# Layer-norm statistics of 16 of the 20 attention tiles: from VectorE's bn_stats to two passes of ScalarE with row sums

**Trace summary.** How to read it: one execution, slowest core, us unless ns; L and a number is a source line. 1 busy time by engine, 2 the same in 40 slices (tenths; PEclk the granted TensorE clock), 3 DMA queues, 4 the chain that set the end, 5 groups by cost and what they waited for, 6 DMA issues and landing times.

```text
span 1258.1 us, 17885 instructions; the slowest of 8 cores (1227.5 to 1258.1 us)
## 1 busy us (share of the span) xinstructions
PE 1040.5 (83%) x5112; PEld 492.1 (39%) x5112; DVE 632.2 (50%) x1486; ACT 508.4 (40%) x911; POOL 267.1 (21%) x324
## 2 busy tenths in 40 slices
PE   1775988898865699998999989999799577996884
PEld 0332434344322245543454434554344433443332
DVE  5889898986522214552155412554124443325554
ACT  6696555456322153343523435223312111224554
POOL 0001111100132322201222012121001314545551
PEclk9979998899987799999999999999899578998887
DMA  8856679983689999889973899627574947626641
GB/s 269 268 167 137 120 123 149 179 168 101 217 269 291 302 232 144 116 160 304 181 111 68 172 301 154 93 59 213 147 235 159 244 169 231 231 87 205 206 165 51
DMA packets 117724, 226.42 MB, mean 180 GB/s; under 512 B 11355, under 2 KB 55131, under 8 KB 117632
## 3 DMA queue, kind: packets, MB, share of 16 engines
q1 hardware_dynamic: 71456, 147.48, 39.1%
q0 software_dynamic: 46176, 77.81, 32.4%
HBM read 223.56 MB, written 71.96 MB: 235 GB/s over the span
## 4 chain that ended last, share of the span: by engine, by line
PE 48%; DMA 16%; DVE 12%; DVEq 9%; issue 6%; ACT 3%; another core or an unknown queue 2%; ACTq 2%; SPq 2%; POOL 1%; POOLq 0%
PE bank L605 33%; PE bank L819 9%; DMA wr<-wfr_b 6%; DMA x_hbm<-xr 4%; DMA vst<-Wfv 4%; DVEq L1118 3%; PE bank L688 2%; DVEq L1094 2%; DVEq L1128 1%; DVE xm_r L1106 1%; DMA wst<-Wk 1%; DVEq L1424 1%; DVE st L1092 1%; PE bank L792 1%
## 5 line engine op out<-in xcount | busy, mean ns | idle before, releaser
L605 PE MATMUL bank<-ym,wr 128*128 128x512 bf16 x1024 | 231.2, 383 | 38.5 <-DMA wr<-wfk_b 27.5
L605 PE MATMUL bank<-Wfv_s,kk 128*128 128x512 bf16 x1024 | 225.4, 379 | 0.0
L819 PE MATMUL bank<-Wxp,xgT 128*128 x704 | 174.3, 400 | 26.1 <-DVE rg L1419 12.1
L605 PEld LDWEIGHTS bank<-ym,wr 128*128 128x128 bf16 x1024 | 99.6, 99 | 162.3 <-issue 52.7
L605 PEld LDWEIGHTS bank<-Wfv_s,kk 128*128 128x128 bf16 x1024 | 100.1, 98 | 115.5
L1280 DVE TENSOR_TENSOR kk<-kk 128x512 bf16<-128x512 bf16 x128 | 63.0, 501 | 153.5 <-ACT kk L1014 152.2
L1014 ACT ACTIVATE kk<-bank 128x512 bf16<-128x512 f32 x128 | 75.9, 595 | 146.3 <-PE bank L605 144.8
L1306 DVE TENSOR_TENSOR bank<-bank,rr 128x512 f32<-128x512 f32 x32 | 22.4, 700 | 223.5 <-PE bank L605 221.4
L819 PEld LDWEIGHTS bank<-Wxp,xgT 128*128 128x128 bf16 x704 | 70.4, 102 | 113.1 <-issue 51.5
L1061 ACT COPY xgT<-bank 128x1024 bf16<-128x1024 bf16 x44 | 44.3, 1007 | 129.8 <-PE bank L792 91.2
L605 PE MATMUL bank<-wr,yn 128*128 128x512 bf16 x256 | 65.8, 419 | 24.5 <-DMA wr<-wfr_b 23.8
(11 more groups left out here) (189 smaller groups left out, 1432.9 us busy)
## 6 DMA issues: line engine op xcount, KB each, us to landing
wr<-wfk_b SPq DMA_DIRECT2D x16, 2048.0 KB, 14.7
vst<-Wfv SPq DMA_DIRECT2D x16, 1024.0 KB, 10.4
wexp_b<-WexpT POOLq DMA_DIRECT2D x64, 256.0 KB
Wxp<-wexp_b SPq DMA_DIRECT2D x7, 2048.0 KB, 15.4
xin<-x SPq DMA_DIRECT2D x16, 512.0 KB, 6.0
wfk_b<-Wfk POOLq DMA_DIRECT2D x32, 256.0 KB, 8.9
xr<-x SPq DMA_DIRECT2D x16, 512.0 KB, 5.7
x_hbm<-xr SPq DMA_DIRECT2D x16, 512.0 KB, 8.9
```

The lines of the kernel that those rows point to most:

```text
L605: m = e.matmul(out, lhs(kt), rhs(kt), start=(kt == 0), stop=(kt == n - 1))
L819: m = e.matmul(YB[YBI[t]][h][:], xgT[t % XTR][:, kt * 128:(kt + 1) * 128], Wxp[kt][:, bass.ds(start + h * C, C)], start=(i == 0), stop=(i ...
```

**Old kernel.**

| | before |
|---|---|
| median of 3 executions | 1263.32 us (1247.63 to 1286.62) |
| the profiled execution's own time | 1259.71 us |
| its span on the slowest core | 1258.1 us |
| PE, DVE, ACT, POOL busy | 83%, 50%, 40%, 21% |

**Task.**

```python
def _ln(x, g, b):
    m = x.mean(-1, keepdims=True)
    v = x.var(-1, keepdims=True)
    return (x - m) * jax.lax.rsqrt(v + LN_EPS) * g + b
...
xn = _ln(x, ln1_g, ln1_b)
xp = _shift(xn)
k = (xn * mix_k + xp * (1.0 - mix_k)) @ Wk
v = (xn * mix_v + xp * (1.0 - mix_v)) @ Wv
r = jax.nn.sigmoid((xn * mix_r + xp * (1.0 - mix_r)) @ Wr)
wkv = _wkv(k, v, time_decay, time_first)
x = x + r * wkv @ Wo
yn = _ln(x, ln2_g, ln2_b)
yp = _shift(yn)
kk = jnp.square(jax.nn.relu((0.5 * yn + 0.5 * yp) @ Wfk))
rr = jax.nn.sigmoid(yn @ Wfr)
return x + rr * (kk @ Wfv)
```

**Patch.** For tiles 4 to 19 ScalarE makes the statistics itself. One pass sums the row (its full-size result goes to z as scratch), a small instruction makes the negative mean, a second pass squares the row less its mean and sums that, and another small instruction makes the variance. VectorE's `dve_ln` is left out of the loop. Tiles 0 to 3 and the four of each later chunk keep VectorE's statistics.

```diff
+    sums = [const_at(f"sums{i}", [128, 2], F32) for i in range(2)]
...
     def act_z_small(e, q):
-        e.wait_ge(bn1, q + 1)
+        if NC <= q < NG + NC:
+            if q % 4 == 0:
+                e.wait_ge(tp, u_t(q // 4 - 1, 7) + 1)
+            e.wait_ge(xin_ld[XBUF[q]], 16 * xin_n(q))
+            e.activation(z[q % 4][:], XIN[XBUF[q]][:], ACT.Identity, accum_out=sums[q % 2][:, 0:1])
+            e.drain()
+            e.activation(ngm[q % 2][:], sums[q % 2][:, 0:1], ACT.Identity, scale=-1.0 / D)
+            e.drain()
+            e.activation(z[q % 4][:], XIN[XBUF[q]][:], ACT.Square, bias=ngm[q % 2][:, 0:1], accum_out=sums[q % 2][:, 1:2])
+            e.drain()
+            e.activation(mv[q % 2][:, 1:2], sums[q % 2][:, 1:2], ACT.Identity, scale=1.0 / D)
+            e.drain()
+        else:
+            e.wait_ge(bn1, q + 1 if q < NC else q + 1 - NG)
         act_ln_small(e, mv[q % 2], rs[q % 2], ngm[q % 2])
...
                 else:
                     dve_ym(e, 0, dd)
-            for q in LNS[c].get(d, []):
-                dve_ln(e, q)
         dve_lsum(e, NC * NT - 1)
```

**After the run.** The edit cost 1.4% of the run time.

The changed kernel took 1275.63 us (median of 4, 1270.65 to 1295.93) beside 1274.97 us before (median of 4, 1247.63 to 1386.91). The medians mix in executions in which one half of the chip ran slower for all kernels; without those, the ratio is 1.0143 with a 95% interval of 1.0088 to 1.0198. So the change costs 1.4%, about 18 us (0.0143 x 1258), and stays within 2%.

What follows compares the result with a forecast made beforehand. It took ScalarE to bound the first blocks (42 to 80 us) and VectorE 80 to 108 us. Terms of 13.6 + 8 + 1 + 6, about 28 us, on the profiled 1259.7 us gave 1288 us, range 1270 to 1306 us.

Steps and rivals of the forecast that it cites:

- The cost of a tile: ScalarE's new work per moved tile: two passes at 1.24 us, two small instructions at 0.3 us and drains, about 3.4 us.
- The term of the first four tiles: Tiles 4 to 7, where ScalarE never waits for their statistics: all new work on the path, 4 x 3.4 = 13.6 us.
- Tiles 8 to 11: ScalarE waited about 5.5 us here for 13.6 us of new work, so 8 us more.
- Tiles 12 to 15: ScalarE waited 13 us here, which nearly covers the new work, so 1 us more.
- Tiles 16 to 19: ScalarE waited about 8 us here, part of it for a transfer, so 6 us more.
- the lower bound of 7 us: Other twelve tiles: 41 us of new passes against 33.8 us of ScalarE's waits, so at least 7 us remain.
- The forecast that later stages give little back: After attention: the later stages start when it ends, so little of the 28 us is given back.
- The way to the other side: VectorE bounds all of attention and losing 29 us shortens it, about 1235 us; chance of faster by over 2%: 0.03.

**Why the prediction was right in its direction and too large.**

The forecast was 1288 us, 28 us more than before and slower by over 2% as the likeliest case. Measured were 1275.63 us and 1.43%, about 18 us: in the range, slower as forecast, but within 2%. The loop runs over 32 blocks. Tiles 4 to 7 stand behind blocks 0 to 3, tiles 8 to 11 behind 6 and 7, tiles 12 to 15 behind 12 to 15 and tiles 16 to 19 behind 24 to 27; the forecast was a sum of one term for each group.

**The main cause.** ScalarE does 3.06 us of new work per moved tile, and in blocks 0 to 3 it had no wait that the work could fill (busy 32.2 of 38 us before), so there the work goes straight onto the path: 12.2 us for four tiles, and block 6 started 12.6 us later. Moving tiles 4 to 7 alone made the kernel 12.3 us slower (ratio 1.0098, interval 1.0070 to 1.0126), two thirds of the loss; putting only those four back left 0.47%, about 6 us.

**The cost of a tile** was taken as 3.4 us, from two passes at 1.24 us. It was 3.06: the passes take 1.05 and 1.15 us, with two readouts of 0.19 and two small instructions of 0.20. The term of the first four tiles was mis-sized by about that, 13.6 against 12.6 us at block 6 and 12.3 timed.

**Tiles 8 to 11** were put at +8 us. With these tiles alone moved, blocks 6 to 10 took 4.5 us more. At the measured 3.06 us a tile the same reckoning gives 12.2 less the 5.5 us of waits, 6.7; the other 2.2 us are the step that failed: ScalarE's new work was set only against ScalarE's own waits, and VectorE's relief was left out of the sum. From block 4 to 8 VectorE was the engine that set the pace (busy 26.9 of 28 us from 80 to 108 us), and block 8 started 3 us sooner without the statistics. With no statistics on either engine these blocks got 7.2 us shorter, so 4.5 us more means that the passes cost nearly their full 12.2 us there (11.7).

**Tiles 12 to 15** were put at +1 us and gave back 4. This is the same failed step. The 13 us of waits covered the new work, as forecast, and the passes ended before VectorE's statistics would have: the instruction that makes the scale from them ran 1.6 and 5.5 us earlier in blocks 12 and 13. VectorE set the pace and was rid of about 1.8 us a tile. With no statistics on either engine blocks 12 to 14 got 4.0 us shorter, with these tiles alone moved 3.6: here the passes cost almost nothing.

**Tiles 16 to 19** were put at +6 us; 4.3 us were lost from block 24 to 31 (13.6 to 17.9), near enough. The place differs: nothing up to block 28 (-1.2 us), all of it behind the last tile. With these tiles alone moved the last three blocks lost 4.0 us.

**The waits.** The 33.8 us that ScalarE was said to wait for the other twelve tiles counted two waits, 7.6 us, of tiles that weren't moved. The moved ones waited 26.2 us. The sum per group had the right waits (5.5 + 13 + 8), so this touches only the lower bound of 7 us that was drawn from the 33.8.

**The sum.** Measured at the last block of the loop: 12.6 + 4.6 - 4.0 + 0.4 + 4.3 = 17.9 us, against 28.6. The two terms for tiles 8 to 15 make 8.4 us of the gap (9 forecast, 0.6 measured): about 2.3 from the price of a tile, 6.1 from the relief of VectorE that was left out. The forecast that later stages give little back fits: 17.9 us at the last block, 18 us in the timed ratio. That the two agree so closely is chance: the interval of the ratio runs from 11 to 25 us, and the two profiled executions differ by 16.8 us between the slowest cores and by 10.7 us between the medians of eight cores.

**The way to the other side**, VectorE bounding the whole loop and 29 us less, fell: with the statistics left out on both engines, and so no new work on ScalarE at all, the kernel took 9.5 us less, not 29, and block 4 started 1.3 us earlier, little more than the scatter of 0.8 us.

The Trainium skill, page "Perfetto Trace Analysis", section "Optimization Strategy", says that the most contended engine can change over a kernel's regimes. The trace agrees: ScalarE from 42 to 80 us (busy 32.20 of 38), VectorE from 80 to 108 us (26.85 of 28).

**What to carry to other kernels.**

Before moving work from one engine to another, cut the stage into its blocks and ask of each which engine waits there: here the same move cost 12 us in four blocks where the receiver never waited, and shortened the loop by 4 us in four blocks where it had waited 13 us for the very result and the giver set the pace. Set the new work against the receiver's waits and also count how much sooner the giver gets on, block by block. Of the four groups only tiles 12 to 15 shortened their blocks. Whether moving them alone makes the kernel faster isn't shown: its executions scattered from 1254.97 to 1353.76 us, and at the last block 1.4 us of the gain were left.

**What the runs showed of the hardware.**

- A ScalarE instruction over 128x1024 took 1.05 us with constant scale and bias, 1.15 us with the bias from a pointer and 1.24 us with both from pointers. The small ones over 128x1 show the same step, 0.20 us without a pointer and 0.29 us with one.
- Each pass with a row sum was followed by one more instruction of 0.19 us, shown as ACTIVATION_READ_ACCUMULATOR.
- While ScalarE held the path in the first blocks, the granted TensorE clock from 42 to 80 us was 0.82 after against 0.87 before, with TensorE busy 27.2 against 29.9 us; from 80 to 108 us it was 0.76 against 0.87. Over the eight cores it was 0.80 to 0.89 against 0.87 to 0.96, then 0.76 to 0.82 against 0.81 to 0.91. No run parts that from the wait itself; but from block 0 to 6 the change loses 13.0 us and 12.2 of them are ScalarE's new work, which leaves about 1 us for anything else.
